# The last expert has two slots at least, and the last slot's rows are gathered beside those of the slot ahead of it

## The diff under test

The last expert is given two slots at least, so the slot count's upper bound goes from 27 to 28. The loop over the slots no longer does the last two. Behind it GpSimd gathers the next-to-last slot's rows into `acc` and the last slot's rows into a buffer `acc_end` of their own, once the store of the slot before them has landed, and then stores the two as they get ready. The row lists of the two slots are copied to fixed columns early (`tail_columns`), and `acc_end` is cleared once, as its gather skips the rows that the slot doesn't fill. VectorE adds the last slot's bias rows to `acc_end` ahead of the downward product's end, and then each half of the product from the accumulators.

```diff
-    SLOTS = (TOPK * N + NE * (P - 1)) // P
-    assert DH == 3 * TH and NT == 10 and KD == 8 and F == HALF and D == 2 * HALF and SLOTS == 27 and ER <= HALF
+    SLOTS = (TOPK * N + P + 1 + NE * P - 2) // P
+    assert DH == 3 * TH and NT == 10 and KD == 8 and F == HALF and D == 2 * HALF and SLOTS == 28 and ER <= HALF
...
         acc = at("acc", 28, [P, D], F32)
+        acc_end = at("acc_end", 16, [P, D], F32)
...
+            pool.memset(slot_min[:, 0:NE - 1], 1.0)
+            pool.memset(slot_min[:, NE - 1:NE], 2.0)
...
             gather(0)
             gather(1)
             pool.wait_ge(slots_ready, 2)
-            used = pool.value_load(toti[0:1, 2, NE - 1:NE], min_val=NE, max_val=SLOTS)
+            used = pool.value_load(toti[0:1, 2, NE - 1:NE], min_val=NE + 1, max_val=SLOTS)
             gather(2)
-            for s in range(SLOTS):
-                if s + 3 <= NE:
+            pool.memset(acc_end[:, :], 0.0).then_inc(xp_ready, 1)
+            for s in range(SLOTS - 2):
+                if s + 3 <= NE + 1:
                     gather(s + 3)
-                elif s + 3 <= SLOTS:
+                else:
                     with pool.If(used >= s + 3):
                         gather(s + 3)
-                if s < NE:
+                if s + 2 < NE + 1:
                     add_rows(s)
                 else:
-                    with pool.If(used > s):
+                    with pool.If(used > s + 2):
                         add_rows(s)
+
+            def tail(q):
+                return bass.IndirectOffsetOnAxis(ap=tail_rows[:, q:q + 1], axis=0)
+
+            pool.wait_ge(xp_ready, NT + 1)
+            pool.wait_ge(slots_ready, 5)
+            but_one = pool.value_load(tail_slots[0:1, 0:1], min_val=NE, max_val=SLOTS)
+            but_two = pool.value_load(tail_slots[0:1, 1:2], min_val=NE - 1, max_val=SLOTS)
+            wait_alone(pool, sum_st, 16 * but_two)
+            pool.indirect_dma_start(out=acc[:, :], out_offset=None, in_=out, in_offset=tail(0)).then_inc(acc_ld, 16)
+            pool.indirect_dma_start(out=acc_end[:, :], out_offset=None, in_=out, in_offset=tail(2), bounds_check=N - 1, oob_is_err=False).then_inc(end_ld, 16)
+            wait_alone(pool, sum_ready, but_one)
+            pool.indirect_dma_start(out=out, out_offset=tail(1), in_=acc[:, :], in_offset=None, bounds_check=N - 1, oob_is_err=False).then_inc(sum_st, 16)
+            wait_alone(pool, sum_ready, used)
+            pool.indirect_dma_start(out=out, out_offset=tail(2), in_=acc_end[:, :], in_offset=None, bounds_check=N - 1, oob_is_err=False).then_inc(sum_st, 16)
             wait_alone(pool, sum_st, 16 * used)
...
-            link(dve.tensor_scalar(tot[:, 2, :], tot[:, 1, :], 1.0, None, ALU.max))
+            link(dve.tensor_tensor(tot[:, 2, :], tot[:, 1, :], slot_min[:, :], ALU.max))
...
+            def tail_columns():
+
+                used = dve.value_load(toti[0:1, 2, NE - 1:NE], min_val=NE + 1, max_val=SLOTS)
+                for q in range(2):
+                    dve.tensor_scalar(tail_slots[0:1, q:q + 1], tot[0:1, 3, NE - 1:NE], -1.0 - q, None, ALU.add)
+                for q, (rows, back) in enumerate(((slot_sb, 2), (slot_out, 2), (slot_out, 1))):
+                    dve.tensor_copy(tail_rows[:, q:q + 1], rows[:, ds(used - back, 1)]).then_inc(slots_ready, 1)
+
...
                     slot_dve(0, e, slot, None, True, very_first=True)
+                    tail_columns()
                     dve.reg_mov(s_reg, 1)
...
             s_end = dve.snap(s_reg, min_val=1, max_val=SLOTS)
-            for b, g in enumerate((ga, gb)):
-                dve.tensor_scalar(g[:, :], eb[1][:, 2 * F + b * HALF:2 * F + (b + 1) * HALF], gate[:, ds(s_end - 1, 1)], None, ALU.mult).then_inc(end_dve, 1)
-            for b, g in enumerate((ga, gb)):
+            dve.wait_ge(end_ld, 16)
+            dve.scalar_tensor_tensor(acc_end[:, :], eb[1][:, 2 * F:], gate[:, ds(s_end - 1, 1)], acc_end[:, :], ALU.mult, ALU.add).then_inc(y_ready, 1)
+            dve.wait_ge(y_ready, s_end)
+            for b in range(2):
+                o = slice(b * HALF, (b + 1) * HALF)
                 dve.wait_ge(end_mm, b + 1)
-                dve.wait_ge(end_dve, b + 1)
-                dve.scalar_tensor_tensor(g[:, :], ps[:, b, :], gate_up[:, ds(s_end - 1, 1)], g[:, :], ALU.mult, ALU.add).then_inc(end_dve, 1)
-            dve.wait_ge(acc_ld, 16 * s_end)
-            for b, g in enumerate((ga, gb)):
-                dve.wait_ge(end_dve, b + 3)
-                ins = dve.tensor_tensor(acc[:, b * HALF:(b + 1) * HALF], acc[:, b * HALF:(b + 1) * HALF], g[:, :], ALU.add)
+                ins = dve.scalar_tensor_tensor(acc_end[:, o], ps[:, b, :], gate_up[:, ds(s_end - 1, 1)], acc_end[:, o], ALU.mult, ALU.add)
             ins.then_inc(sum_ready, 1)
```

More of the change, by code:

```diff
@@ L137, in build @@
         toti = sb("toti", [P, 3, NE], I32)
+        slot_min = sb("slot_min", [P, NE], F32)
+        tail_rows = sb("tail_rows", [P, 3], I32)
+        tail_slots = sb("tail_slots", [1, 2], I32)
         posf = sb("posf", [P, TOPK, NT], F32)
@@ L273, in build @@
         g1_done = sem("g1_done"); ab_done = sem("ab_done"); silu_done = sem("silu_done"); hid_ready = sem("hid_ready")
-        hid_mm = sem("hid_mm"); hidt_hi = sem("hidt_hi"); hidt_done = sem("hidt_done"); g2_done = sem("g2_done"); end_mm = sem("end_mm"); end_dve = sem("end_dve"); y_ready = sem("y_ready"); sum_ready = sem("sum_ready"); sum_st = sem("sum_st")
+        hid_mm = sem("hid_mm"); hidt_hi = sem("hidt_hi"); hidt_done = sem("hidt_done"); g2_done = sem("g2_done"); end_mm = sem("end_mm"); y_ready = sem("y_ready"); sum_ready = sem("sum_ready"); end_ld = sem("end_ld"); sum_st = sem("sum_st")
         acc_ld = sem("acc_ld"); ohg_ready = sem("ohg_ready"); gate_mm = sem("gate_mm")
```

## The program it belongs to

```python
logits = xn @ Wg + bg
vals, idx = jax.lax.top_k(logits, K)            # K = 2 of E = 8
topk_w = jax.nn.softmax(vals, axis=-1)
...
def step(acc, params):
    W1a_e, b1a_e, W1b_e, b1b_e, W2_e, b2_e, w_e = params
    a = xf @ W1a_e + b1a_e
    b = xf @ W1b_e + b1b_e
    y = jax.nn.silu(a) * b @ W2_e + b2_e
    return (acc + w_e[:, None] * y, None)
...
x = x + _L0_ffn_ref(_layernorm(x, axis=-1)[None], ...)[0]
```

## The kernel as it stood

| what | value |
|---|---|
| time, median of 3 runs | 1195.72 us (1195.71 to 1196.56) |
| profiled execution | 1196.99 us, its span 1195.2 us |
| TensorE busy (matmul) | 1157.2 us, 97% of the span |
| VectorE busy | 797.6 us, 67% |
| ScalarE busy | 378.2 us, 32% |
| GpSimd busy | 184.4 us, 15% |
| chain that ended last | PE 88%, DVE 4%, DMA 3%, ACT 2%, issue 2% |

### Its profile

One profiled execution on the slowest core, in us unless ns is written; L12 is line 12 of the kernel. 1 busy time (PEld: TensorE's weight loads), 2 busy tenths in 40 slices (PEclk: granted clock), 3 DMA queues, 4 the chain that ended last, 5 costly groups with the idle time before them and its releaser, 6 DMA issues.

```text
span 1195.2 us, 19570 instructions
## 1 busy us (share of the span) xinstructions
PE 1157.2 (97%) x6581; PEld 614.4 (51%) x6582; DVE 797.6 (67%) x1382; ACT 378.2 (32%) x537; POOL 184.4 (15%) x182
## 2 busy tenths in 40 slices
PE   8999999999999999999999999889999999999994
PEld 4444565566555666654444555444555545554552
DVE  6875577647753778648896777757485674847543
ACT  5522223213222232223443332245152442524210
POOL 3500011001100111100002121011222222212211
PEclk9999999999999999999999999889999999999998
DMA  7301154213431334314345464289774956646321
GB/s 261 119 27 53 36 114 105 69 61 85 106 87 46 123 129 135 127 59 116 93 111 153 163 205 143 84 279 386 245 261 147 337 176 250 249 169 224 118 70 50
DMA packets 106445, 172.48 MB, mean 144 GB/s; under 512 B 52346, under 2 KB 53162, under 8 KB 106384
## 3 DMA queue, kind: packets, MB, share of 16 engines
q1 hardware_dynamic: 49648, 113.19, 27.3%
q0 software_dynamic: 13984, 48.00, 12.1%
q10 hardware_dynamic: 42752, 10.49, 4.8%
HBM read 128.76 MB, written 34.22 MB: 136 GB/s over the span
## 4 chain that ended last, share of the span: by engine, by line
PE 88%; DVE 4%; DMA 3%; ACT 2%; issue 2%; ACTq 1%; DVEq 0%; SPq 0%; POOL 0%; POOLq 0%
PE ps L307 27%; PE ps L310 26%; PE ps L308 26%; PE ps L1051 2%; PE ps L1245 2%; PE ps L973 1%; DMA x_in<-in_x 1%; PE ps L1253 1%; PE ps L1188 1%; DMA eb<-in_b 1%; DVE stats L1352 1%; ACTq L772 1%; ACT w L320 1%; DVE kmax L1568 0%; PE ps L1003 0%
## 5 line engine op out<-in xcount | busy, mean ns | idle before, releaser
L307 PE MATMUL ps<-w,xt 128*128 128x512 f16 x480 | 182.5, 380 | 1.6 <-DVE q_s L1636 1.0
L308 PE MATMUL ps<-w,xt 128*128 128x512 f16 x480 | 182.3, 380 | 0.0
L310 PE MATMUL ps<-w,xt 128*128 128x512 f16 x480 | 182.2, 380 | 0.0
L307 PE MATMUL ps<-ew,xgt 128*128 128x512 f16 x368 | 140.2, 381 | 1.8 <-DVE xgt L1787 1.8
L308 PE MATMUL ps<-ew,xgt 128*128 128x512 f16 x368 | 140.0, 380 | 0.0
L310 PE MATMUL ps<-ew,xgt 128*128 128x512 f16 x368 | 109.9, 380 | 0.0
L307 PE MATMUL ps<-h,adj 128*128 128x342 f16 x300 | 88.9, 308 | 0.0
L308 PE MATMUL ps<-h,adj 128*128 128x342 f16 x300 | 88.7, 307 | 0.0
L1809 DVE SCALAR_TENSOR_TENSOR ga<-ps,eb 128x512 f32<-128x512 f32 x23 | 15.8, 687 | 103.3 <-PE ps L310 100.8
L310 PEld LDWEIGHTS ps<-w,xt 128*128 (+1 forms) x480 | 47.0, 98 | 56.9 <-issue 0.6
L307 PEld LDWEIGHTS ps<-w,xt 128*128 (+1 forms) x480 | 47.0, 98 | 54.9 <-issue 3.0
(11 more groups left out here) (289 smaller groups left out, 2173.8 us busy)
## 6 DMA issues: line engine op xcount, KB each, us to landing
est<-in_W1a SPq DMA_DIRECT2D x64, 256.0 KB, 4.4
est<-in_W1b SPq DMA_DIRECT2D x64, 256.0 KB, 5.5
est<-in_W SPq DMA_DIRECT2D x32, 512.0 KB
stage<-in_wqkv SPq DMA_DIRECT2D x48, 256.0 KB, 2.7
cnt<-cnt_scratch POOLq DMA_DIRECT2D x10, 640.0 KB, 5.2
cnt_scratch<-cnt_sb POOLq DMA_DIRECT2D x26, 240.0 KB, 2.7
x_in<-in_x SPq DMA_DIRECT2D x10, 512.0 KB, 4.2
x<-in_x SPq DMA_DIRECT2D x10, 512.0 KB, 3.2
```

The costliest lines, as they stand in the source:

```text
L307: pe.matmul(o, lhs[0], rhs[n][0], start=first, stop=False, skip_group_check=True)
L308: pe.matmul(o, lhs[0], rhs[n][1], start=False, stop=False, skip_group_check=True)
L310: mm = pe.matmul(o, lhs[1], rhs[n][0], start=False, stop=last, skip_group_check=True)
```

## Expected

TensorE was taken to bound the kernel up to the last expert slot, then a chain through `out`. Taking store and read out and folding the additions saves 3.29 us: 1195.72 - 3.29 = 1192.43, range 1191.0 to 1193.8 us.

## On the chip

About level: a run takes 0.25% less time than it did.

The kernel after takes 1193.27 us, the median of 20 runs (1192.14 to 1194.77), against 1196.3 us for the kernel before in 20 runs (1194.69 to 1198.74). The ratio is 0.9975, with a 95% interval from 0.9969 to 0.9981: some 3.0 us, or a quarter of a per cent, faster. Single runs of one kernel scatter by 2.6 and 4.1 us here, about as much as the difference. So the places where the kernels differ are read from stretches inside one trace, measured from an instruction that they share, and the times from many runs.

The account below looks back on a forecast made before the run.

Parts of the forecast that it names:

- the end hangs on the chain store, read, additions, store: After the last matmul: store 3.39 us, read 4.37 us, two additions, last store; the additions wait 2.00 us for the read.
- the last store follows VectorE's end as before, and the end follows the store: At the tail, the last store can follow 1182.20 as it now follows 1185.49, 3.29 us less.
- The hedge that fewer branches behind the last store may give something back: At the tail, fewer branches may give back as much as small additions cost, some tenths of a microsecond at most.
- what is added lies beside the path: Before the first tail read's user, 4.69 us are spare for skipped branches, two register loads and the second read.
- the way to a slower end that the prediction named: GpSimd, walking skipped branches, brings both tail reads over 10 us late: about 1199 us; slower by over 0.2% had 0.04.

## Looking back

### Why the prediction was right

The prediction was 1192.4 us against a before of 1195.72 us, a gain of 3.29 us. Measured were 1193.27 against 1196.3 us, and a ratio of 0.9975 (0.9969 to 0.9981), some 3.0 us. Of the 0.84 us between the forecast time and the measured one, 0.58 us come from the kernel before, whose median over 20 runs lies above that of the first three, and 0.26 us from the gain.

**The main cause.** At the end of the kernel before, the last slot's rows of `out` were read only after the next-to-last slot's store had landed, and two additions came after that read. The change reads them early, which it may do since both slots belong to one expert and share no row, and adds in the course of the scaling. From the last `hidt` conversion (VectorE's last step on the hidden rows, for which TensorE's last product waits) to VectorE's end the kernel before takes 10.25 us and the kernel after 6.96 us: 3.29 us, the number of the forecast. With the read put back behind the store and the additions apart, all else of the change kept, the kernel took 1196.23 us against 1196.77 us before, ratio 0.9997 (0.9988 to 1.0006): without these parts at most 1.4 us of the gain can be left, and the stretch in its trace is 9.38 us.

**The step "the end hangs on the chain store, read, additions, store"** held. With the early read but the additions apart the ratio was 0.9984 (0.9976 to 0.9993), and by the trace the read was worth 2.10 us and the fold 1.19 us, where the rows of before gave 2.00 and 1.29. The two are not independent: with the additions folded and the read late, the kernel took 1197.63 us, ratio 1.0006 (0.9997 to 1.0015), since then the bias addition and both scalings, 2.8 us in all, stand behind the read instead of beside TensorE. Its stretch is 11.35 us, so the fold pays only behind an early read.

**The step "the last store follows VectorE's end as before, and the end follows the store"** held: from VectorE's end to the issue of the last store it is 1186.33 - 1185.49 = 0.84 us before and 1181.76 - 1180.87 = 0.89 us after; from there to the end of the span 8.87 and 8.84 us. The hedge that fewer branches behind the last store may give something back came to nothing measurable.

**The step "what is added lies beside the path"** held in its outcome, with one size off. The forecast had the first tail read spare by 4.69 us; it was 1170.65 - 1167.1 = 3.5 us. The read was issued 1162.43 - 1157.98 = 4.45 us behind the store before it, in the kernel before 1162.93 - 1159.31 = 3.62 us. In the kernel after that store landed 3.4 us after its issue, about 1.0 us ahead of the read, and the profile gives the idle time as "issue" instead of the store's DMA. So the read did not wait for the store but for GpSimd's own work; that this is the walk over the skipped branches and the two register loads follows from the program, and no run takes them out. That and a landing of 4.7 us for 4.37 us ate a quarter of the spare time. It was the way to a slower end that the prediction named, and it had 3.5 us to go before it would have cost anything. The price named for it, about 1199 us, isn't worked out there: a read that is 10 us late, with 4.69 us to spare, would give 1192.4 + 5.3 = 1197.7 us.

**What the forecast missed** is that the last slot's read became much smaller too, since the unfilled places are skipped (0.04 MB for 0.52 MB): issued late, it took 2.85 and 3.17 us in two kernels, where the kernel before has 4.37 us. Issued early it doesn't show, as nobody waits for it. An estimate from these two traces and the one of before is that a change that only skipped those places would be worth 0.55 to 0.87 us; no run tried it.

The Trainium skill, page "DMA: Bandwidth & Descriptors", section "Anatomy of one DMA — SWDGE (gpsimd) path", gives a fixed cost of about 2.0 us and a variable part of the bytes over 436 GB/s. An estimate from that page is 3.2 us for the 0.52 MB read and 2.1 us for the 0.04 MB one. The traces agree on the shape, as a twelfth of the bytes or less still took 2.85 or 3.17 us of 4.37 us, and not on the size, as they are 0.7 to 1.2 us longer; the measured times decide. The same page's section "Rules for kernel authors" advises to issue a DMA early and wait for it late, so that its fixed cost overlaps. The trace of after agrees: the same read takes 4.2 us and costs nothing.

### What to carry to other kernels

Where a read-modify-write in HBM closes a kernel, look for data that cannot meet (here rows of one expert): the read that waits for a store only for safety's sake can then go up beside an earlier one, into a buffer of its own. Fold the final additions into the operation that empties the accumulators only once their operand is early; with a late operand the fold puts more work behind it (here 11.35 us to VectorE's end for 10.25 us before). When a change is worth a quarter of a per cent and single runs scatter by as much, take a shared instruction as zero point and compare stretches, and let many runs confirm the sum. A difference that lies ahead of that point need not be the change's: here the two profiled executions are 1.33 us apart there, and in one of them the granted clock of TensorE was at half for 3 us near the start.

### What the runs showed of the hardware

A gather of 128 rows with most places out of bounds (0.04 MB) landed in 2.85 and 3.17 us in two kernels, the full one (0.52 MB) in 4.37 us. It began 1179.70 - 1178.83 = 0.87 us after the store that released it had landed, the full one 1179.81 - 1179.55 = 0.26 us. The stores have a bounds check as that gather has, and in the kernel before the last of them begins 0.84 us after VectorE's end; the full gather has none. So most of this difference goes with the check in these traces, but no run takes the check alone out.

In the kernel after and its three variants GpSimd needed 3.42 to 3.44 us from the end of the issue of the last store in the loop to the issue of the read behind it, across five skipped rounds of branches and two register loads; the profile gives that as "issue", not as a wait. The store landed about 1 us before the end of this stretch.

In the first 30 us of one execution of the kernel before, the granted clock of TensorE was 0.50 of full speed from 21 to 24 us, after 2.24 us without work, and the same eight turns took 1.80 us instead of 1.09 us. In the kernel after, with 1.82 us without work at that place, and in a variant with 2.19 us there, it stayed at 1.00. Why it fell in the one execution isn't shown.
